# Attention units between feed-forward steps, or one by one inside them

**Profile.** The page is one execution under the profiler, slowest core; times in us unless marked ns, Lnnn a source line. Parts: engine busy times, 40 slices in busy tenths (PEclk is TensorE's granted clock), DMA queues, the critical chain, the costliest instruction groups (busy, mean ns, idle before and its releaser), DMA issues.

```text
span 6830.3 us, 51271 instructions; the slowest of 8 cores (6746.2 to 6830.3 us)
## 1 busy us (share of the span) xinstructions
PE 4319.3 (63%) x18224; PEld 1862.6 (27%) x18224; DVE 1428.4 (21%) x2651; ACT 2037.6 (30%) x2432; POOL 125.2 (2%) x151
## 2 busy tenths in 40 slices
PE   0022586767757676777777766585768576777771
PEld 0012232322223232233333322232323232333330
DVE  2233012110121112111111232113220322212222
ACT  0011233222343233333333333233323233333330
POOL 1000000000000000000000000000000000000000
PEclk9999977777888888888888888898889888998885
DMA  6889554424545554454356454542324223232132
GB/s 90 118 120 129 133 141 117 123 69 121 136 111 136 138 130 106 131 142 131 92 150 156 106 132 124 126 141 102 109 90 148 90 106 112 91 146 111 68 117 105
DMA packets 333738, 809.95 MB, mean 119 GB/s; under 512 B 65960, under 2 KB 241320, under 8 KB 266928
## 3 DMA queue, kind: packets, MB, share of 16 engines
q1 hardware_dynamic: 181616, 666.14, 28.6%
q0 software_dynamic: 151872, 140.54, 17.3%
HBM read 930.36 MB, written 157.29 MB: 159 GB/s over the span
## 4 chain that ended last, share of the span: by engine, by line
PE 49%; ACT 21%; DVE 12%; DMA 10%; issue 5%; SPq 1%; DVEq 1%; ACTq 0%
PE f_y L940 27%; PE f_h L891 16%; ACT L112 10%; DMA w1ring<-w1c 6%; ACT f_h L112 4%; PE a_kv L618 2%; DMA ln_x<-xfh 2%; DVE a_cb L112 2%; PE a_kv L623 2%; DVE a_p L112 2%; ACT a_bnt L112 1%; DVE a_tA L112 1%; ACT a_bnp L112 1%; DVE ln_stg L112 1%; DMA ln_x<-xown 1%
## 5 line engine op out<-in xcount | busy, mean ns | idle before, releaser
L891 PE MATMUL f_h<-f_xn,w1ring 128*128 128x512 bf16 x8192 | 1978.6, 398 | 768.6 <-ACT f_h L112 495.8
L112 ACT ACT_TABLE_LOAD x688 | 882.7, 1283 | 4518.2 <-PE a_kv L623 2419.7
L940 PE MATMUL f_y<-f_w,f_h 128*128 128x512 bf16 x8192 | 1837.4, 388 | 34.4 <-DVE accf L112 34.4
L891 PEld LDWEIGHTS f_h<-f_xn,w1ring 128*128 128x128 bf16 x8192 | 798.0, 101 | 1944.6 <-issue 1222.7
L940 PEld LDWEIGHTS f_y<-f_w,f_h 128*128 128x128 bf16 x8192 | 812.7, 99 | 1053.7 <-issue 241.6
L112 DVE SCALAR_TENSOR_TENSOR accf<-f_y,se_tm,accf 128x512 bf16<-128x512 f32 x224 | 168.2, 751 | 3127.0 <-PE f_y L940 3127.0
L618 PE MATMUL a_kv<-a_xn,a_wk 128*128 128x512 bf16 x512 | 178.6, 512 | 869.5 <-DVE a_p L112 834.8
L112 ACT ACTIVATE f_h<-f_h,b_s 128x512 bf16<-128x512 f32 x1024 | 703.7, 687 | 69.6 <-PE f_h L891 14.9
L399 PE MATMUL ln_tr<-ident_s,ln_xn 128*128 128x128 f32 x256 | 62.1, 424 | 435.5 <-DVE ln_xn L112 435.5
L112 DVE TENSOR_TENSOR_SCAN a_cb<-a_p,carries,consts 128x512 f32<-128x512 f32 x256 | 328.6, 1284 | 27.3 <-DVE a_p L112 0.9
L618 PEld LDWEIGHTS a_kv<-a_xn,a_wk 128*128 128x128 bf16 x512 | 59.0, 120 | 972.0 <-issue 948.4
(11 more groups left out here) (67 smaller groups left out, 1382.5 us busy)
## 6 DMA issues: line engine op xcount, KB each, us to landing
f_w<-w2c SPq DMA_DIRECT2D x256, 1024.0 KB, 6.2
w1ring<-w1c SPq DMA_DIRECT2D x256, 1024.0 KB, 5.5
w1c<-w POOLq DMA_DIRECT2D x64, 1024.0 KB, 28.0
w2c<-w POOLq DMA_DIRECT2D x64, 1024.0 KB, 22.1
f_xn<-xnscr SPq DMA_DIRECT2D x32, 1024.0 KB, 17.2
a_wk<-wkc SPq DMA_DIRECT2D x64, 256.0 KB, 4.1
a_wv<-wvc SPq DMA_DIRECT2D x64, 256.0 KB, 4.8
ln_x<-xfh SPq DMA_DIRECT2D x16, 512.0 KB, 6.2
```

Source lines behind the costliest of these rows:

```text
L112: ins = fn(*a, **k)
L891: ins = t.matmul(hps[ctg % NHPS][:, 0:FCH], w1ring[:, slot * KT * W1CO + kt * W1CO + ct * P: slot * KT * W1CO + kt * W1CO + (ct + 1) * P], ...
L940: ins = t.matmul(yps[tt][:, 0:MMW], hsb[:, kc * FCH + tt * P: kc * FCH + (tt + 1) * P], w2ring[:, slot * KCG * MMW + k2 * MMW: slot * KCG ...
```

**Old kernel.**

- time, median of 2: 6801.46 us (6771.18 to 6831.74)
- the profiled execution: 6831.8 us, span of its slowest core 6830.3 us
- TensorE busy: 4319.3 us (63%)
- ScalarE busy: 2037.6 us (30%)
- VectorE busy: 1428.4 us (21%)
- mean granted TensorE clock, core 0: 0.863
- f_h matmuls (w1, L891): 1978.6 us busy, 768.6 us idle before
- f_y matmuls (w2, L940): 1837.4 us busy, 34.4 us idle before
- k and v matmuls (L618, L623): 178.6 and 143.2 us busy, 869.5 us idle before
- output projection matmuls (L759): 71.8 us busy, 140.6 us idle before

**Reference program.**

```python
xn = _layernorm(x, axis=-1)
x = x + attn(xn, Wk, Wv, Wo, gate, freqs) + ffn(xn, gate_w, w1, b1, w2, b2)

# attn (B, T, DM = 4096-token sequences, 1024 wide; 16 heads of 64)
k = jnp.exp(1j * ((x @ Wk).reshape(Bb, Tt, H, D) * 10.0))
v = (x @ Wv).reshape(Bb, Tt, H, D)
rotors = jnp.exp(1j * (t[:, None, None] * freqs))
out_pos = real(cumsum(v * rotors, axis=1) * conj(rotors)) / sqrt(t + 1)
k_shifted = jnp.roll(k, 1, axis=1).at[:, 0].set(0.0)
out_assoc = real(cumsum(v * conj(k_shifted), axis=1) * k) / sqrt(t + 1)
out = (out_pos * g_pos + out_assoc * g_assoc).reshape(Bb, Tt, HD) @ Wo

# ffn: 8 experts, all computed for every token, the top one kept
for e in range(8):
    h = jax.nn.gelu(x_flat @ w1[e] + b1[e], approximate=False)   # 1024 -> 4096
    y = h @ w2[e] + b2[e]                                        # 4096 -> 1024
    out = out + jnp.where(expert_idx == e, expert_w, 0.0)[:, None] * y
```

**Patch.** The attention units are no longer emitted in a group at the end of each of the 32 steps. A counter is advanced after each of the eight w1 blocks and after each of the two output halves, ten times a step, 320 times in all, and each time the units due by then are emitted: 81 units over 320 slots. The order of the units is the same.

```diff
+            SLOTS_TOTAL = max(1, NCH * (NCOB + NH))
+            au_slot = [0]
+
+            def au_tick():
+                au_slot[0] += 1
+                emit_attn_units(au_slot[0] * len(attn_units) // SLOTS_TOTAL)
+
             for gi in range(NCH):
...
                     tok_t_f1[(e, c, cob)] = tok_t_f1ct[(e, c,
                                                         cob * NW1C + NW1C - 1)]
+                    au_tick()
 
                 for hh in range(NH):
...
                             if e == 0:
                                 tok_v_acc[(0, c, tt)] = V.tok
-
-                emit_attn_units((gi + 1) * len(attn_units) // max(1, NCH))
+                    au_tick()
```

**Effect.** Run time went down by 6.4%.

The changed kernel takes 0.936 times the time of the kernel before (95% interval 0.931 to 0.941), which on 6801.46 us is 6366 us; the execution profiled took 6364.7 us, against 6831.8 us before.

The account below looks back on a forecast made before the run. TensorE's idle time was taken as the bound: -1030 + 320 + 225, about -485 us on 6801, gave near 6320 us. The likeliest time was put at 6330 us, with 6140 to 6550 us for eight cases in ten.

Parts of the forecast that it names:

- The two gains: TensorE: waits on VectorE's products vanish, about -930 us; tiles' first matmuls run warm, about -100 us.
- the two costs: TensorE: gelus delayed behind tiles, +270 us with some +50 us for restarts; w1 waits at step boundaries, +225 us.
- The main cause: Shared PSUM banks between feed-forward steps: 834.8 us of waits and 97.9 us before the output projection vanish, about -930 us.
- What it would run warmer: A tile's sixteen first matmuls on TensorE no longer start after a 23.5 us pause: about -100 us over 64 tiles.
- The stall on ScalarE: Tiles delay the next gelu and TensorE stands 12.92 us; 51 tiles pay in place of about 30: +270 us.
- Restarts at the lower clock: TensorE matmuls that restart at a lower clock after the stalls on ScalarE: some +50 us.
- The boundary: Token and first w1 loads queued behind a w2 piece: 14 us at each of 32 boundaries, +225 us.
- The strongest case for the other side: Boundary casts make loads take 25 us, stalls restart cold; boundaries give back about 600 us, tiles 400: near 6770 us.

**Why the prediction was right.**

The time forecast was 6330 us; the measured ratio puts it at 6366 us. The two gains and the two costs were those forecast. Several counts behind their sizes were off, and in part the errors cancelled.

**The main cause.** In the kernel before, channel tiles were emitted two or three in a row, all share one pair of PSUM banks, and each went TensorE, ScalarE, VectorE, ScalarE, VectorE before the next tile's matmuls could write there. TensorE stood 23.5 to 27 us at 33 such places, 834.8 us, and 97.9 us more before the output projection, in front of step work that needed neither bank. The forecast was that a distance of about four slots takes all of it, -930 us. Both waits are zero after the change, -932.7 us. That it is the distance, and not the place inside a step, was shown by emitting the same units at the same average rate but two at a time: 28 waits, 706.8 us in all, came back and the kernel took 1.037 times the time of before.

**What it would run warmer.** About -100 us was forecast from k and v matmuls that no longer start at the lower clock; they and the output projection are 68.0 us shorter (178.6 to 137.1, 143.2 to 128.1 and 71.8 to 60.4 us busy). The term was oversized. It took the gain over all 64 tiles, where only 33 had waited for VectorE and started slowly (25 fewer at 1.68 us each make the 41.5 us of the k matmuls); and it read the 3.57 us as the time of sixteen matmuls, where the row has eight. Besides, 8 tiles behind the first output half now wait 7 to 9 us for their weights and start at the lower clock all the same, eight matmuls in 3.57 us in place of 1.89.

**The stall on ScalarE.** A tile ahead of a gelu costs 12.92 us, and the forecast was that 51 pay it in place of 30, +270 us. The trace has +250.0 us, and the price holds; both counts were too high. It is 45 long waits in place of 22, 288.5 us more, and the short waits became 38.5 us less. The 51 counted the five tiles at a boundary, whose stall the wait on w1 covers. The rest of the 495.8 us of before was some 420 waits of about half a microsecond, which belong to the gelus themselves. Reading the total as "most of it tiles" was a mistake that the difference of the counts hid. Restarts at the lower clock were put at +50 us: f_h is busy 63.1 us longer on the cores compared, and 79.1 us on core 7 of both traces. A kernel with 22 tiles ahead of a gelu in place of 44 had 22 long waits in place of 45, and 286.7 us less of them, 12.5 us each. The order of ScalarE's one queue is what makes it: in the timeline the first f_h bank was full at about 3065.9 us (half of the 3.62 us from 3064.07), and its gelu ran at 3079.8, behind the tile. The Trainium skill states it as a rule (PSUM — Partial Sum Buffer, section "Engine vs sequencer instructions"): "ScalarE/VectorE/GpSimdE queues are strict FIFO." By that rule the gelu stays behind the tile that was emitted ahead of it, and the trace agrees. Two loads of ScalarE's function tables fall into the stall, 2.6 of its 12.92 us: 1283 ns each in the mean of 688. The Trainium skill (ScalarE: Activation LUTs, section "What ACT_TABLE_LOAD costs") gives about 1283 ns for the load, which this trace matches, and about 1380 ns of drain on top for a switch. The trace does not show the drain here: from the end of the tile's last sine at 3078.41 us to the gelu at 3079.78 it is 1.37 us, the load and hardly more.

**The boundary.** The forecast was 14 us at each of 32 boundaries once the units no longer cover the loads, 430 us (32 times 14 is 448) in place of 205, so +225 us; measured +225.8 us (272.8 to 498.6). The price per boundary holds: 444.7 us at the 31 boundaries, 14.3 us each. That the difference matches too is luck. The 205 us left out a wait of 67.3 us as the first of the run. The first wait was 33.6 us, and the 67.3 us stood at the start of the fifth step, where the loads of an attention chunk held the queue behind a tile; spreading the units brought it to 25.8 us. And 96.7 us of the waits of before were not at boundaries but inside the steps, and fell to 23.6 us. Neither fall had been foreseen, and without them the waits on w1 would have risen by more. The cause is the order of the load queue, as the forecast had it: with the tokens and two w1 blocks issued ahead of the w2 pieces the waits on w1 fell from 498.6 to 127.7 us, none of it at a boundary, and the time to 5934.5 us, 0.875 of before.

**What was missed.** Two new waits, for a tile's weights (63.4 us where 34.7 was) and of the second output half on VectorE (+12.6 us), were in no term; together +41.3 us. The forecast was 36 us low. The output projection's other waits (for its weights above all) fell by 17.9 us, which was in no term either.

**The strongest case for the other side** was that casts issued at every boundary stretch each wait to 25 us, so that boundaries give back 600 us. It holds in part: the waits of the first experts are up to 26.7 us, but the last cast is issued at 4245 us of the span, and the waits behind that are mostly 10 to 12 us. In the mean they come to 14.3 us.

**What to carry to other kernels.**

When background work is cut into units that share a buffer, the distance between two units must be longer than the time in which a unit holds that buffer; count back-to-back pairs in the emission order and multiply by the wait in the trace, and the gain of spreading them is known ahead. Then price the two things that the old grouping hid. One is what each unit does to the in-order queue of the other engines where it now stands (here 12.92 us if a gelu comes next, nearly nothing behind the last gelu of a step). The other is which loads were landing in the group's shadow. Those are mended by the order of the load queue: here that was worth about 400 us more, nearly as much as the change itself. And look at what a background unit puts into the load queue: one load that has to wait for another engine holds every load behind it (25 us at one boundary here, in a wait of 67.3).

**What the runs showed of the hardware that was not expected.**

The wait at a boundary is longer where casts run beside it. Changed kernel, TensorE's timeline, the first boundary of the run and two late ones:

```profile
926.81 5.00 PE L898 MATMUL f_h<-f_xn,w1ring 128*128 128x512 bf16 x16 [26.65 <-DMA w1ring<-w1c]
...
5584.45 9.45 PE L898 MATMUL f_h<-f_xn,w1ring 128*128 128x512 bf16 x32 [10.90 <-DMA w1ring<-w1c]
...
5747.81 9.45 PE L898 MATMUL f_h<-f_xn,w1ring 128*128 128x512 bf16 x32 [10.68 <-DMA w1ring<-w1c]
```

The same loads take 10.7 to 10.9 us from the end of a step to the first matmul where no cast is running, and 26.65 us where casts are; the last cast is issued at 4245.42 us. That the casts are the cause was not tested by itself.

The clock is read from the windows view of the changed kernel (stretch and length, busy time of TensorE, weight loads, VectorE, ScalarE and GpSimd, then granted clock, DMA share and GB/s). The second and third row take single stretches out of the first: TensorE at work ahead of the stall, and just back at work after it.

```profile
3064.00:3085.00 21.00, 8.08 (x32) 3.20 (x30) 8.48 (x17) 12.99 (x16) 0.00 (x0) 0.67 0.64 130
...
3064.00:3068.00 4.00, 3.69 (x18) 1.47 (x15) 0.00 (x0) 3.34 (x5) 0.00 (x0) 1.00 1.10 276
...
3081.00:3082.00 1.00, 1.00 (x4) 0.44 (x3) 0.85 (x2) 0.25 (x1) 0.00 (x0) 0.50 0.00 0
```

In this stall of 12.92 us TensorE went back to the lower of its two clock levels (1.2 against 2.4 GHz): the granted clock is 1.00 while it works ahead of the stall and 0.50 when it starts again, 0.67 in the mean of the whole stretch. The sixteen f_h matmuls after the stall took 5.0 us where sixteen in a run take 3.61. So this stall costs about 14.3 us.
